# Turning x in two bursts of eight, buffers declared by size, and the last group in halves

## The chip, the cores and the metric

One core of one Trainium2 chip runs the kernel. A core has five engines with a queue of instructions each: TensorE (PE in the profile; its weight loads are PEld), VectorE (DVE), ScalarE (ACT), GpSimd (POOL) and SyncE (SP), and 16 DMA engines that they share. The metric is the device time of one execution in microseconds.

## The reference

A graph layer on 50,000 nodes with 256 features and 25,000 edges, sorted by their target `dst`:

```python
feat = concatenate([x[dst], x[src] - x[dst]], axis=-1)   # 25000 x 512
h = relu(feat @ W1 + b1)                                 # 512 hidden
msg = h @ W2 + b2                                        # 256
out = segment_sum(msg, dst, num_segments=50000)
deg = segment_sum(ones, dst, num_segments=50000)
x = layernorm(x + out / (deg + 1e-8))                    # over the 256 features
```

All of it is float32. A node without an edge only gets `layernorm(x)`.

## The kernel before

The edges lie in 49 groups of 512, and a group in four tiles of 128 edges. Rows of x are fetched by indirect DMAs of GpSimd's queue (`xi` for the targets, `xj` for the sources, 128 rows each), turned by TensorE so that features lie on partitions, and split in two parts, `xt_hi` and `xt_lo`, whose sum is the float32 value. A float32 product is three matmuls: high by high, low by high, high by low. Layer 1 has four output chunks c of 128 hidden units, with four chunks k of 128 inputs each: 12 matmuls of 512 columns for one c. Layer 2 adds six matmuls for each c. The hidden values are split in the same way (`hidden` on ScalarE makes `h_hi` and the rectified value, `split_h` on VectorE makes `h_lo`).

Messages with the same target are summed along the sorted edges by a scan on VectorE (`segment_sums`, two scans of 512 columns), turned back by eight transpositions (`turn_back`), divided by the degree and added to the residual in `hold` (`rows_before_norm`), and normalised: statistics on VectorE, root on ScalarE, scale and shift on VectorE, the affine on ScalarE (`final_row`). The last row of each target is then scattered into the output by an indirect DMA of GpSimd's queue (`scatter`).

Beside that, all 50,000 rows are loaded in 97 blocks of 512 rows, normalised and stored in the "fill" phase, steps -1 to 19; only then may edge rows overwrite their nodes, in the "scatter" phase, steps 20 to 49. `hold` keeps 21 groups for that reason. In step u every engine runs a list written out by hand over c = 0 to 3: TensorE turns group u+1, computes layer 1 of group u, layer 2 of groups u-1 and u, and turns group u-1 back; ScalarE and VectorE split, rectify, normalise blocks and finish group u-2. `rows_before(u)` says how many edge rows are scattered before step u, and `parts` deals a step's rows and blocks out over the four c.

Turned x has two banks of PSUM (`turn[:, k % 2]`), layer 1 two (`l1[:, c % 2]`), layer 2 four. The waits that matter here are in `turn_x`: chunk k of group s needs `xt_lo_done` at 4s + k - 1 (line 522), which says that VectorE has emptied that bank of chunk k-2; and in `layer1`, which at c = 0 needs all four low parts of its group, and at each c the low hidden part of two chunks before. Step 1 of TensorE also waits for the degrees (`cols_ready`, line 572), which VectorE copies out after its list of step 0 (`finish_degrees`).

At the end GpSimd waits for all scatters (lines 382 and 383, 21 waits), and the program closes.

Of the kernel before, what the change touches and what calls it, by code (L numbers as in the profile page):

```python
# [5 lines left out]
F32 = mybir.dt.float32  # L6
# [7 lines left out]
P = 128  # L14
# [38 lines left out]
def rows_before(u):  # L53

    evenly = GROUPS * TILES * (u - FILL_STEPS) // (LAST + 2 - FILL_STEPS)
    return evenly if u > LAST + 1 else min(evenly, TILES * (u - 3))

# [6 lines left out]
def live(s):  # L64

    return 0 <= s < GROUPS
# [8 lines left out]
def gnn_residual_layernorm(nc, x, src, dst, W1, b1, W2, b2, same_dram, carry_dram, out):  # L75
    with ExitStack() as ctx:
# [9 lines left out]

        ident = sb("ident", [P, P], F32)
# [4 lines left out]
        b1_col = sb("b1_col", [P, HC], F32)  # L92
        b2_row = sb("b2_row", [P, FEAT], F32)
        eps = sb("eps", [P, 1], F32)

        hold = sb("hold", [P, HOLD, TILES, FEAT], F32)
        ends_same = sb("ends_same", [1, EROWS], F32)
        carry = sb("carry", [EROWS, 1], F32)

# [22 lines left out]

        take = sb("take", [P, GROUPS, 2 * TILES], I32)
        put = sb("put", [P, GROUPS, TILES], I32)
        inv_deg = sb("inv_deg", [P, GROUPS, TILES], F32)

        xi = sb("xi", [P, 2, TILES, FEAT], F32)
# [5 lines left out]
        same = sb("same", [P, 2, GROUP], BF16)  # L133
        sums = sb("sums", [P, MC, GROUP], F32)
        e_stats = sb("e_stats", [P, 2, TILES, 3], F32)
# [4 lines left out]
        node = sb("node", [P, SLOTS, NODE_ROWS, FEAT], F32)  # L140
        n_stats = sb("n_stats", [P, SLOTS, NODE_ROWS, 3], F32)
# [78 lines left out]
        def step_blocks(u, phase):  # L220
# [5 lines left out]
            return [(b, b % SLOTS, b // SLOTS) for b in range(blocks_before(u), blocks_before(u + 1))]  # L226

        def parts(items):

            cuts = [(len(items) * c + 2) // HC for c in range(HC + 1)]  # L230
            return [items[a:b] for a, b in zip(cuts, cuts[1:])]
# [19 lines left out]
        def _(sp):  # L251
# [44 lines left out]
            for u in range(2, FILL_STEPS):  # L296
                step(u, u % 2, "fill", last_fill=u == FILL_STEPS - 1)
            scatter_steps(step)


        @block.gpsimd
        def _(pool):
# [54 lines left out]
            def step(u, par, phase):  # L357
                gathers = live(u + 2) and not (u < 0)
                blocks = parts(step_blocks(u, phase))
                rows = parts(finished_rows(u, phase))  # L360
                if phase == "fill" and live(u):
                    add_residual(u, par)
                if gathers:
                    gather_start(u + 2, par)
                for c in range(HC):
                    if gathers:
                        gather(u + 2, par, c)
                    if phase == "fill":
# [12 lines left out]
            scatter_steps(step)  # L381
            for slot in range(HOLD):
                pool.wait_ge(scattered[slot], 16 * TILES * len(range(slot, GROUPS, HOLD)))


        @block.scalar
        def _(act):
# [48 lines left out]
            def edge_root(s, par):  # L436
# [3 lines left out]
                    .then_inc(e_root, 1)  # L440

            def final_row(s, t):
                act.wait_ge(e_ready, s + 1)
# [23 lines left out]
            def step(u, par, phase):  # L467
                blocks = parts(step_blocks(u, phase))
                rows = parts(finished_rows(u, phase))
                for c in range(HC):  # L470
# [20 lines left out]
            scatter_steps(step)  # L491
            edge_root(LAST, 0)
            for t in range(TILES):
                final_row(LAST, t)


        @block.tensor
        def _(pe):
# [56 lines left out]
            def turn_back(s, par, half):  # L555

                if half == 0:
                    pe.wait_ge(summed, MC * s + MC)
                bank = l2[:, par, half].rearrange("p (t f) -> p t f", f=FEAT)
                for t in range(2):  # L560
# [6 lines left out]
            def step(u, par, phase):  # L567
# [5 lines left out]
                for c in range(HC):  # L573
                    if live(u + 1):
                        turn_x(u + 1, 1 - par, c)
                    if u < 0 and c == 1:
                        turn_table(3, deg_row)
# [15 lines left out]
        def _(dve):  # L593
# [121 lines left out]
            def segment_sums(s, par):  # L715
# [4 lines left out]
                for m in range(MC):  # L720
# [5 lines left out]
                        .then_inc(summed, 1)  # L726

            def rows_before_norm(s, par, half):

                dve.wait_ge(turned_back, 2 * s + half + 1)  # L730
                dve.wait_ge(residual, s + 1)
                slot = s % HOLD
                bank = l2[:, par, half].rearrange("p (t f) -> p t f", f=FEAT)
                for t in range(2):
# [8 lines left out]
            def edge_stats(s, par):  # L743
                wait(dve, y_done, 2 * s + 2)
                rows = hold[:, s % HOLD]
                for t in range(0, TILES, 2):
                    last = pair_stats(e_stats[:, par, t:t + 2], rows[:, t:t + 2])
                last.then_inc(e_var, 1)

            def edge_scale(s, par):  # L750
# [41 lines left out]
            dve.wait_ge(residual, FILL_STEPS)  # L792
            scatter_steps(step)
            edge_scale(LAST, 0)

# [22 lines left out]
```

## Time and profile before

| | |
|---|---|
| median of 3 runs | 1017.41 us (1016.7 to 1020.44) |
| the profiled execution | 1017.7 us |
| its span | 1015.9 us |
| TensorE busy | 960.7 us (95%), 4715 matmuls |
| VectorE busy | 720.0 us (71%) |
| ScalarE busy | 631.9 us (62%) |
| GpSimd busy | 686.2 us (68%) |
| DMA | 181.04 MB, mean 178 GB/s |

A busy share is an average over the whole span. The ends of matmuls are modelled, so the distance from one start to the next tells more of TensorE than the length of a row does. A wait is put down to the work that ended last before it.

### The profile page before, as it was taken

How to read it: one execution, taken by the hardware profiler on the slowest of the kernel's cores; microseconds unless marked ns; L12 is line 12 of the kernel's file. 1: busy time of each engine (PE TensorE's matmuls, PEld its weight loads, DVE VectorE, ACT ScalarE, POOL GpSimd, SP SyncE). 2: the span in 40 equal slices, each digit the busy share in tenths (PEclk: the TensorE clock that was granted, in tenths of full speed). 3: DMA queues.
4: the chain of work that ended last, by engine and by line, in shares of the span. 5: the costliest groups of instructions: out<-in, count | busy, mean ns of one | idle time of the engine just before them, and what ended most of it. 6: DMA issues, size and time to landing. Idle time of an engine off the chain costs nothing. (4 is left out here: it accounts for less than half of the span.)

```text
span 1015.9 us, 14146 instructions
## 1 busy us (share of the span) xinstructions
PE 960.7 (95%) x4715; PEld 787.0 (77%) x4715; DVE 720.0 (71%) x1335; ACT 631.9 (62%) x1234; POOL 686.2 (68%) x711
## 2 busy tenths in 40 slices
PE   2689999999999999999999999999999999999990
PEld 1578888888888888878888888888888888888880
DVE  5779889889889889866666566565665666656652
ACT  3877777777777777765555555555555555555552
POOL 6557657666566666567777777777777777777624
PEclk9899999999999999999999999999999999999995
DMA  7999899899988988822222332333333333333211
GB/s 233 306 333 305 308 302 314 294 305 302 316 297 311 312 291 303 286 75 73 77 84 84 97 88 90 97 96 92 102 95 94 103 96 97 100 102 98 87 35 51
DMA packets 65557, 181.04 MB, mean 178 GB/s; under 512 B 14245, under 2 KB 22074, under 8 KB 65484
## 3 DMA queue, kind: packets, MB, share of 16 engines
q1 hardware_dynamic: 35416, 108.99, 30.4%
q0 software_dynamic: 28224, 69.34, 23.0%
q10 hardware_dynamic: 1844, 1.81, 0.6%
q8 instruction: 37, 0.61, 0.3%
q14 instruction: 36, 0.29, 0.1%
HBM read 110.91 MB, written 76.94 MB: 185 GB/s over the span
## 5 line engine op out<-in xcount | busy, mean ns | idle before, releaser
L535 PE MATMUL l<-xt_hi,w_hi 128*128 128x512 f32 (+1 forms) x784 | 327.9, 418 | 0.9 <-DVE h_lo L712 0.9
L537 PE MATMUL l<-xt_lo,w_hi 128*128 128x512 f32 (+1 forms) x784 | 311.4, 397 | 0.0
L539 PE MATMUL l<-xt_hi,w_lo 128*128 128x512 f32 (+1 forms) x784 | 308.4, 393 | 0.0
L432 ACT ACTIVATE h_hi<-l,b_col 128x512 fp32r<-128x512 f32 x196 | 134.6, 687 | 268.9 <-PE l L539 268.3
L712 DVE TENSOR_TENSOR h_lo<-l,h_hi 128x512 fp32r<-128x512 f32 x196 | 135.3, 690 | 196.6 <-ACT l L433 196.6
L338 POOL DMA_INDIRECT out_dram<-hold,put x196 | 201.8, 1029 | 80.7 <-issue 54.2
L331 POOL DMA_INDIRECT xi<-in_x_dram,take x196 | 192.5, 982 | 84.4 <-issue 43.9
L331 POOL DMA_INDIRECT xj<-in_x_dram,take x196 | 191.0, 975 | 53.8 <-issue 47.8
L413 ACT ACTIVATE node<-node,n_shift,n_rstd 128x256 f32<-128x256 f32 x294 | 155.1, 594 | 47.7 <-DVE n_shift L648 47.7
L539 PEld LDWEIGHTS l<-xt_hi,w_lo 128*128 128x128 f32 x784 | 148.1, 189 | 35.9
L535 PEld LDWEIGHTS l<-xt_hi,w_hi 128*128 128x128 f32 x784 | 148.8, 190 | 28.9 <-DVE h_lo L712 1.5
L653 DVE TENSOR_TENSOR xt_lo<-turn,xt_hi 128x512 fp32r<-128x512 f32 x196 | 133.4, 681 | 53.3 <-ACT xt_hi L427 53.0
L537 PEld LDWEIGHTS l<-xt_lo,w_hi 128*128 128x128 f32 x784 | 149.1, 190 | 25.4
L549 PE MATMUL l<-h_hi,w_hi 128*128 128x512 f32 (+1 forms) x392 | 159.0, 406 | 0.0
L550 PE MATMUL l<-h_lo,w_hi 128*128 128x512 f32 (+1 forms) x392 | 154.5, 394 | 0.0
L551 PE MATMUL l<-h_hi,w_lo 128*128 128x512 f32 (+1 forms) x392 | 154.2, 393 | 0.0
L427 ACT ACTIVATE xt_hi<-turn 128x512 fp32r<-128x512 f32 x196 | 115.4, 589 | 24.4 <-PE turn L525 22.0
L634 DVE BATCH_NORM_STATS2 n_stats<-node 128x6 f32<-128x512 f32 x194 | 127.9, 701 | 2.3 <-DMA node<-in_x_dram 2.3
L433 ACT ACTIVATE l<-l,b_col 128x512 f32<-128x512 f32 x196 | 127.9, 653 | 0.0
L319 POOL TENSOR_SCALAR node<-node,n_rstd,n_shift 128x256 f32<-128x256 f32 x94 | 52.3, 557 | 99.0 <-DVE n_shift L648 97.6
L723 DVE TENSOR_TENSOR_SCAN sums<-same,sums,l 128x512 f32<-128x512 bf16 x96 | 117.1, 1262 | 0.0
L445 ACT ACTIVATE hold<-hold,e_shift,e_rstd 128x256 f32<-128x256 f32 x196 | 108.8, 597 | 0.4 <-DVE e_shift L756 0.4
(72 smaller groups left out, 890.5 us busy)
## 6 DMA issues: line engine op xcount, KB each, us to landing
node<-in_x_dram SPq DMA_DIRECT2D x97, 512.0 KB, 6.1
out_dram<-node SPq DMA_DIRECT2D x97, 512.0 KB, 4.4
same<-same_dram SPq DMA_DIRECT2D x49, 128.0 KB, 3.3
xi<-in_x_dram,take POOLq DMA_INDIRECT x196, 3.3
xj<-in_x_dram,take POOLq DMA_INDIRECT x196, 3.0
out_dram<-hold,put POOLq DMA_INDIRECT x196, 2.4
hold<-in_L_gnn_W_dram ACTq DMA_DIRECT2D x1, 1024.0 KB, 12.2
hold<-in_L_gnn_W_dram ACTq DMA_DIRECT2D x1, 512.0 KB, 16.7
```

The lines of the kernel that those rows point to most:

```text
L331: nc.gpsimd.indirect_dma_start(rows[:, par, t], None, x, bass.IndirectOffsetOnAxis(ap=take[:, s, first + t:first + t + 1], axis=0))\
L338: nc.gpsimd.indirect_dma_start(out, bass.IndirectOffsetOnAxis(ap=put[:, s, t:t + 1], axis=0), hold[:, s % HOLD, t], None, bounds_check=NOD ...
L413: last = nc.scalar.activation(node[:, slot, r], node[:, slot, r], ACT.Identity, bias=n_shift[:, slot, r:r + 1], scale=n_rstd[:, slot, r:r ...
L432: nc.scalar.activation(h_hi[:, c], l1[:, c % 2], ACT.Relu, bias=b1_col[:, c:c + 1])
L535: nc.tensor.matmul(l1[:, c % 2, cut], w1_hi[:, k, cols], xt_hi[:, par, k, cut], start=(k == 0), stop=False)
L537: nc.tensor.matmul(l1[:, c % 2, cut], w1_hi[:, k, cols], xt_lo[:, par, k, cut], start=False, stop=False)
L539: last = nc.tensor.matmul(l1[:, c % 2, cut], w1_lo[:, k, cols], xt_hi[:, par, k, cut], start=False, stop=(k == KC - 1))
L549: nc.tensor.matmul(l2[:, par, m, cut], w2_hi[:, c, cols], h_hi[:, c, cut], start=(c == 0), stop=False)
L550: nc.tensor.matmul(l2[:, par, m, cut], w2_hi[:, c, cols], h_lo[:, c, cut], start=False, stop=False)
L551: last = nc.tensor.matmul(l2[:, par, m, cut], w2_lo[:, c, cols], h_hi[:, c, cut], start=False, stop=(c == HC - 1))
L653: nc.vector.tensor_tensor(xt_lo[:, par, k], turn[:, k % 2], xt_hi[:, par, k].bitcast(F32), ALU.subtract).then_inc(xt_lo_done, 1)
L712: nc.vector.tensor_tensor(h_lo[:, c], l1[:, c % 2], h_hi[:, c].bitcast(F32), ALU.subtract).then_inc(h_lo_done, 1)
```

## The change

- TensorE turns chunks 0 and 1 of the next group one behind the other at c = 0, and chunks 2 and 3 at c = 2, where it turned one chunk at each c.
- The buffers in SBUF are declared in another order: those whose sizes are multiples of 2 KB come first, the small ones behind them.
- The last group is summed, turned back, added and normalised in two halves of 256 edges each; its turned sums go to the other pair of banks of layer 2.
- The last steps scatter other rows: `rows_before` lets a step take rows of the group before the last finished one, and step 49 has the four rows of the group before the last at c = 1 and those of the last at c = 3.
- The 21 waits for the scatters go from GpSimd's list to SyncE's.

```diff
@@ rows_before(u)
-    return evenly if u > LAST + 1 else min(evenly, TILES * (u - 3))
+    return min(evenly, TILES * max(u - 2, 0)) if u < LAST + 2 else evenly
@@ buffers, in the order in which they are declared
-        ident, w1_hi, w1_lo, w2_hi, w2_lo, b1_col, b2_row, eps, hold, ends_same, carry,
-        take, put, inv_deg, xi, xj, xt_hi, xt_lo, h_hi, h_lo, same, sums, e_stats ... node, n_stats ...
+        w1_hi, w1_lo, w2_hi, w2_lo, hold, xi, xj, xt_hi, xt_lo, h_hi, h_lo, same, sums, node,
+        ident, b2_row, b1_col, eps, ends_same, carry, take, put, inv_deg, e_stats ... n_stats ...
@@ rows of a step, for gpsimd and scalar
-            rows = parts(finished_rows(u, phase))
+        def row_parts(u, phase):
+            rows = finished_rows(u, phase)
+            return parts(rows) if u <= LAST else [[], rows[:-TILES], [], rows[-TILES:]]
@@ end of block.sync, taken from the end of block.gpsimd
+            for slot in range(HOLD):
+                sp.wait_ge(scattered[slot], 16 * TILES * len(range(slot, GROUPS, HOLD)))
@@ block.scalar, end
-            edge_root(LAST, 0)
-            for t in range(TILES):
-                final_row(LAST, t)
+            for half in range(2):
+                last_root(half)
+                for t in range(2 * half, 2 * half + 2):
+                    final_row(LAST, t)
@@ block.tensor, turn_back(s, par, half)
-                if half == 0:
+                if s == LAST:
+                    pe.wait_ge(summed, MC * s + MC * (half + 1))
+                elif half == 0:
                     pe.wait_ge(summed, MC * s + MC)
-                bank = l2[:, par, half].rearrange("p (t f) -> p t f", f=FEAT)
+                if s == LAST:
+                    pe.wait_ge(y_done, 2 * s)
+                bank = l2[:, 1 if s == LAST else par, half].rearrange("p (t f) -> p t f", f=FEAT)
@@ block.tensor, step(u, par, phase)
                 for c in range(HC):
-                    if live(u + 1):
+                    if live(u + 1) and c % 2 == 0:
                         turn_x(u + 1, 1 - par, c)
+                        turn_x(u + 1, 1 - par, c + 1)
@@ block.vector
+            def last_sums(half):
+                if half == 0:
+                    dve.wait_ge(l2_done, HC * LAST + HC)
+                    dve.wait_ge(same_in[0], landed(LAST, 0, 16))
+                    wait(dve, turned_back, 2 * LAST)
+                cut = slice(half * GROUP // 2, (half + 1) * GROUP // 2)
+                before_cut = (half * GROUP // 2 - 1) % GROUP
+                for m in range(MC):
+                    dve.wait_ge(summed, MC * (LAST - 1 + half) + m + 1)
+                    nc.vector.tensor_tensor_scan(
+                        sums[:, m, cut], same[:, 0, cut], l2[:, 0, m, cut], sums[:, m, before_cut:before_cut + 1],
+                        ALU.mult, ALU.add).then_inc(summed, 1)
+            def last_stats(half):
+                dve.wait_ge(y_done, 2 * LAST + half + 1)
+                tiles = slice(2 * half, 2 * half + 2)
+                pair_stats(e_stats[:, 0, tiles], hold[:, LAST % HOLD, tiles]).then_inc(e_var, 1)
+            def last_scale(half):
+                dve.wait_ge(e_root, LAST + half + 1)
...
-            scatter_steps(step)
-            edge_scale(LAST, 0)
+            for u in range(FILL_STEPS, LAST + 1):
+                step(u, u % 2, "scatter")
+            edge_scale(LAST - 1, 1)
+            last_sums(0)
+            last_sums(1)
+            for half in range(2):
+                rows_before_norm(LAST, 0, half)
+                last_stats(half)
+            last_scale(0)
+            last_scale(1)
```

## Rows read from the trace of the kernel before

**Rows 1.** Stretches: us; busy PE, PEld, DVE, ACT, POOL; granted clock; DMA; GB/s
```profile
57.43:77.56 20.13, 20.13 (x94) 16.38 (x93) 13.98 (x28) 13.78 (x30) 9.95 (x12) 0.94 0.95 327
...
77.56:427.10 349.54, 349.54 (x1729) 286.47 (x1728) 312.22 (x648) 268.88 (x559) 226.72 (x243) 1.00 0.90 303
...
1004.92:1015.90 10.98, 0.00 (x0) 0.00 (x0) 0.00 (x0) 0.00 (x0) 0.00 (x0) 0.50 0.01 3
```

**Rows 2.** TensorE in order of time, a later step: start us, us, instruction
```profile
600.94 1.04 PE L563 MATMUL l<-ident,sums 128*128 128x128 f32 x8
...
602.05 0.40 PE L550 MATMUL l<-h_lo,w_hi 128*128 128x512 f32 x1
...
603.22 0.60 PE L525 MATMUL turn<-ident,xi 128*128 128x128 f32 x4
...
603.89 0.40 PE L537 MATMUL l<-xt_lo,w_hi 128*128 128x512 f32 x1
...
620.35 1.03 PE L563 MATMUL l<-ident,sums 128*128 128x128 f32 x8
```

**Rows 3.** TensorE in order of time, steps 0 and 1; last: idle before, releaser
```profile
42.35 1.09 PE L525 MATMUL turn<-ident,xj 128*128 128x128 f32 x4 [5.92 <-DVE xt_lo L653]
...
43.85 0.80 PE L535 MATMUL l<-xt_hi,w_hi 128*128 128x512 f32 x1 [0.42 <-DVE h_lo L712]
...
47.77 0.39 PE L549 MATMUL l<-h_hi,w_hi 128*128 128x512 f32 x1
...
56.66 1.12 PE L525 MATMUL turn<-ident,xi 128*128 128x128 f32 x4 [2.68 <-DVE inv_deg L623]
```

**Rows 4.** VectorE and ScalarE in order of time, step 0
```profile
45.08 0.69 DVE L653 TENSOR_TENSOR xt_lo<-turn,xt_hi 128x512 fp32r<-128x512 f32 x1
...
52.79 0.67 ACT L432 ACTIVATE h_hi<-l,b_col 128x512 fp32r<-128x512 f32 x1
...
54.98 1.30 DVE L634 BATCH_NORM_STATS2 n_stats<-node 128x6 f32<-128x512 f32 x2 [0.24 <-DMA node<-in_x_dram]
...
56.20 0.41 DVE L623 COPY inv_deg<-l 128x98 f32<-128x98 f32 x2
```

**Rows 5.** TensorE and VectorE in order of time, step 20
```profile
437.44 0.50 PE L535 MATMUL l<-xt_hi,w_hi 128*128 128x512 f32 x1 [0.43 <-DVE h_lo L712]
...
437.50 0.69 DVE L653 TENSOR_TENSOR xt_lo<-turn,xt_hi 128x512 fp32r<-128x512 f32 x1
```

**Rows 6.** The last steps in order of time, and waits of line 383
```profile
971.26 0.60 ACT L445 ACTIVATE hold<-hold,e_shift,e_rstd 128x256 f32<-128x256 f32 x1
...
972.66 0.98 POOL L338 DMA_INDIRECT out_dram<-hold,put  x1 [3.65 <-ACT hold L445]
...
991.25 2.45 DVE L723 TENSOR_TENSOR_SCAN sums<-same,sums,l 128x512 f32<-128x512 bf16 x2
...
994.45 1.66 DVE L737 SCALAR_TENSOR_TENSOR hold<-l,inv_deg,hold 128x256 f32<-128x256 f32 x4 [0.75 <-PE l L563]
...
996.14 1.30 DVE L634 BATCH_NORM_STATS2 e_stats<-hold 128x6 f32<-128x512 f32 x2
...
998.22 2.07 ACT L445 ACTIVATE hold<-hold,e_shift,e_rstd 128x256 f32<-128x256 f32 x4 [0.44 <-DVE e_shift L756]
...
1003.93 0.99 POOL L338 DMA_INDIRECT out_dram<-hold,put  x1 [0.30 <-issue]
...
L383 POOLq EVENT_SEMAPHORE  x10: 42/43/4445, 1001.4 to 1006.5; - x10
```

**Rows 7.** The costliest groups: two affine lines of ScalarE | busy us, mean ns
```profile
L413 ACT ACTIVATE node<-node,n_shift,n_rstd 128x256 f32<-128x256 f32 x294 | 155.1, 594 | 47.7 <-DVE n_shift L648 47.7
...
L445 ACT ACTIVATE hold<-hold,e_shift,e_rstd 128x256 f32<-128x256 f32 x196 | 108.8, 597 | 0.4 <-DVE e_shift L756 0.4
```

**Rows 8.** VectorE and TensorE in order of time, an odd step of the fill
```profile
241.28 0.69 DVE L653 TENSOR_TENSOR xt_lo<-turn,xt_hi 128x512 fp32r<-128x512 f32 x1 [0.29 <-ACT xt_hi L427]
...
242.20 0.60 PE L525 MATMUL turn<-ident,xj 128*128 128x128 f32 x4
```

More of the change, by code:

```diff
@@ L84, in sem @@
             return ctx.enter_context(nc.semaphore(name))
-        ident = sb("ident", [P, P], F32)
         w1_hi = sb("w1_hi", [P, KC, HIDDEN], F32R)
@@ L91, in gnn_residual_layernorm @@
         w2_lo = sb("w2_lo", [P, HC, FEAT], F32R)
-        b1_col = sb("b1_col", [P, HC], F32)
-        b2_row = sb("b2_row", [P, FEAT], F32)
-        eps = sb("eps", [P, 1], F32)
         hold = sb("hold", [P, HOLD, TILES, FEAT], F32)
-        ends_same = sb("ends_same", [1, EROWS], F32)
-        carry = sb("carry", [EROWS, 1], F32)
         early = hold[:, HOLD - 6:HOLD - 3].rearrange("p a t f -> p (a t f)")
@@ L121, in gnn_residual_layernorm @@
         tail = hold[0:TAIL, HOLD - 7]
-        take = sb("take", [P, GROUPS, 2 * TILES], I32)
-        put = sb("put", [P, GROUPS, TILES], I32)
-        inv_deg = sb("inv_deg", [P, GROUPS, TILES], F32)
         xi = sb("xi", [P, 2, TILES, FEAT], F32)
@@ L134, in gnn_residual_layernorm @@
         sums = sb("sums", [P, MC, GROUP], F32)
+        node = sb("node", [P, SLOTS, NODE_ROWS, FEAT], F32)
+        ident = sb("ident", [P, P], F32)
+        b2_row = sb("b2_row", [P, FEAT], F32)
+        b1_col = sb("b1_col", [P, HC], F32)
+        eps = sb("eps", [P, 1], F32)
+        ends_same = sb("ends_same", [1, EROWS], F32)
+        carry = sb("carry", [EROWS, 1], F32)
+        take = sb("take", [P, GROUPS, 2 * TILES], I32)
+        put = sb("put", [P, GROUPS, TILES], I32)
+        inv_deg = sb("inv_deg", [P, GROUPS, TILES], F32)
         e_stats = sb("e_stats", [P, 2, TILES, 3], F32)
@@ L138, in gnn_residual_layernorm @@
         e_shift = sb("e_shift", [P, GROUPS, TILES], F32)
-        node = sb("node", [P, SLOTS, NODE_ROWS, FEAT], F32)
         n_stats = sb("n_stats", [P, SLOTS, NODE_ROWS, 3], F32)
@@ L359, in step @@
                 blocks = parts(step_blocks(u, phase))
-                rows = parts(finished_rows(u, phase))
+                rows = row_parts(u, phase)
                 if phase == "fill" and live(u):
@@ L381, in _ @@
             scatter_steps(step)
-            for slot in range(HOLD):
-                pool.wait_ge(scattered[slot], 16 * TILES * len(range(slot, GROUPS, HOLD)))
         @block.scalar
@@ L440, in edge_root, with last_root @@
                     .then_inc(e_root, 1)
+            def last_root(half):
+                act.wait_ge(e_var, LAST + half + 1)
+                tiles = slice(2 * half, 2 * half + 2)
+                nc.scalar.activation(e_std[:, 0, tiles], e_stats[:, 0, tiles, 2], ACT.Sqrt, bias=eps[:, :],
+                                     scale=1.0 / FEAT)\
+                    .then_inc(e_root, 1)
             def final_row(s, t):
-                act.wait_ge(e_ready, s + 1)
+                act.wait_ge(e_ready, s + 1 + (t // 2 if s == LAST else 0))
                 row = hold[:, s % HOLD, t]
@@ L468, in step @@
                 blocks = parts(step_blocks(u, phase))
-                rows = parts(finished_rows(u, phase))
+                rows = row_parts(u, phase)
                 for c in range(HC):
@@ L732, in rows_before_norm @@
                 slot = s % HOLD
-                bank = l2[:, par, half].rearrange("p (t f) -> p t f", f=FEAT)
+                bank = l2[:, 1 if s == LAST else par, half].rearrange("p (t f) -> p t f", f=FEAT)
                 for t in range(2):
@@ L748, in edge_stats @@
                 last.then_inc(e_var, 1)
+            def last_stats(half):
+                dve.wait_ge(y_done, 2 * LAST + half + 1)
+                tiles = slice(2 * half, 2 * half + 2)
+                pair_stats(e_stats[:, 0, tiles], hold[:, LAST % HOLD, tiles]).then_inc(e_var, 1)
+            def last_scale(half):
+                dve.wait_ge(e_root, LAST + half + 1)
+                tiles = slice(2 * half, 2 * half + 2)
+                nc.vector.reciprocal(e_rstd[:, LAST, tiles], e_std[:, 0, tiles]).then_inc(e_inv, 1)
+                dve.wait_ge(e_inv, LAST + half + 1)
+                nc.vector.scalar_tensor_tensor(out=e_shift[:, LAST, tiles], in0=e_stats[:, 0, tiles, 1], scalar=-1.0,
+                                               in1=e_rstd[:, LAST, tiles], op0=ALU.mult, op1=ALU.mult)\
+                    .then_inc(e_ready, 1)
             def edge_scale(s, par):
```

## The prediction

> **What bounds the kernel now.** I read the busy time by stretch first. From 77.56 to 427.10 us TensorE is busy for every microsecond at the full granted clock, while the 16 DMA engines are 0.90 busy and VectorE 312 of 350 us [rows 1]. So TensorE's own stream is the clock of the middle, and another engine counts only where it makes TensorE wait. Next comes the order of TensorE's instructions in one step [rows 2]. The reader is to see how tightly it is packed. From one eight-transposition burst to the next is 620.35 - 600.94 = 19.41 us. Eight transpositions and the matmul behind them take 602.05 - 600.94 = 1.11 us; four and the matmul behind them take 603.89 - 603.22 = 0.67. The difference, 0.44 for four, is 0.11 a transposition, and what is left of the 0.67 is 0.23. A step has 72 matmuls and 24 transpositions, so the usual pace of a matmul is (19.41 - 24 x 0.11) / 72 = 0.233, the same. A change from matmuls to transpositions and back therefore costs hardly anything.
>
> Third I looked for the places where TensorE does wait: at the start [rows 3, 4], at the passage from storing blocks to scattering rows [rows 5], and after the last matmul [rows 6]. The span ends 10.98 us after the last scatter, with no engine busy [rows 1]. These edges are where this change can act.
>
> **The change part by part.** The sum goes against the profiled execution: 1017.7 us, span 1015.9 and 1.8 around it, 0.3 above the median of the three runs (1017.41).
>
> Bursts. Each of 48 steps loses two passages from matmul to transposition. By the 0.67 and 1.11 above (printed to 0.01 us), one costs 0 to 0.01 us: 48 x 2 x 0.005 = **-0.5**, between 0 and -1.0.
>
> What the burst moves is a wait. The turned x has two PSUM banks; k=3 writes the bank of k=1, and waits until VectorE has made the low part of k=1 (L522). Before, that wait stood at c=3; now it stands at c=2, ahead of `layer1(u, 2)` and all that TensorE has behind it. `turn_x` k=1 moves as well, from c=1 to c=0, but its condition (the previous group all split) is one that `layer1` at c=0 has anyway. `layer1` at c=0 and 2 ends 0.44 us later, at c=1 and 3 when it did before.
>
> Start. In step 0 the turning of k=2 waits until 42.35, and `layer1(0, 2)` begins at 43.85 [rows 3]. VectorE ends the low part of k=1 only at 45.08 + 0.69 = 45.77 [rows 4]. With two bursts TensorE stands there until then, turns k=3 in about 0.75 (four at half the granted clock, which it has fallen to) and begins `layer1(0, 2)` near 46.55, 2.7 later. Twelve matmuls take 47.77 - 43.85 = 3.92 there [rows 3] where 12 x 0.233 = 2.80 would be full clock; so 1.1 us goes to the clock, and I let the later ones lose 1.4. They end near 50.75, the two following pieces (six matmuls 1.40, twelve 2.80) near 54.95. ScalarE can take `hidden(0, 3)` at 55.15 where it took it at 52.79 [rows 4]: 2.36 later. VectorE's degree columns, on which step 1 waits, follow; a 0.24 us wait for a block load ahead of them [rows 4] goes, so 56.20 becomes 58.3, and TensorE's 56.66 [rows 3] becomes 58.75: **+2.1**. TensorE has no wait from there to 427, so nothing gives it back. Bounds: if those matmuls run at full clock, +0.8, and if the clock then also stays up through the pause of 2.4 us ahead of step 1 (before, it fell in one of 2.68 [rows 3], and step 1 had a mean of 0.94 over 20.13 us [rows 1]: 2.4 us at half, 1.2 lost), -0.4. If they all run at half clock, +3.3.
>
> Passage. In step 20 `layer1(20, 2)` begins at 437.44. The low part of k=1 ends at 437.50 + 0.69 = 438.19 [rows 5]. Now TensorE waits for it, turns four (0.44), begins at 438.74: 1.3 late, of which 0.44 comes back at c=3: **+0.9**; 0 if a later wait absorbs it.
>
> Ending. The scans start at 991.25 as before. Two scans take 2.45; cut in four they have two more starts, and I allow 2.7, so that they end at 993.95 instead of 993.70. But VectorE's 0.75 us wait for the turning back [rows 6] disappears: the first half is turned during the second half's scans. Two halves of residual and statistics, each half of 1.66 and of 1.30, end at 996.9; the first scale is ready at 997.3, and ScalarE starts there instead of 998.22. A scatter starts 0.8 after its row's normalising ends (972.66 against 971.26 + 0.60), and each takes 0.30 + 0.99 = 1.29 [rows 6]. Before, twelve rows were queued in step 49 at that pace; by the new `rows_before` it is eight, so GpSimd is free in time: first scatter 997.3 + 0.6 + 0.8 = 998.7, fourth 1002.6 instead of 1003.93: -1.3. GpSimd's 21 waits, the last at 1006.5 [rows 6], go to SyncE, where they run beside the close. If the close (9.3 us from there to 1015.9) follows GpSimd's last instruction, it begins after 1002.6 + 1.0 rather than 1006.6: another -1.7. I take **-3.0**; -1.3 if the close needs the landing and its waits too, -3.3 at best.
>
> Buffers by size. No row shows an address. The nearest: ScalarE's 256-column affine has 594 ns in `node` and 597 in `hold` [rows 7], which lie at different distances from a 2 KB boundary by the declared sizes. I take 0, bounded below as a rival. The Trainium skill, "TensorE: Matmul & The Clock Gate", section "Back-to-back issue gap", puts a warm 512-column matmul at 512/2.4 + 2.5 = 216 ns; rows 2 give 233. By the row the move gives 0; were the addresses the whole difference, 3,528 matmuls x 17 ns would take about 60 us off, an estimate from that page that no row supports.
>
> Sum: -0.5 + 2.1 + 0.9 - 3.0 = -0.5, so **1017.2 us**: no change that a measurement of this kernel can tell (about 0.5%, 5.1 us). Its own range adds the ends: -1.0 - 0.4 + 0 - 3.3 = -4.7, 1013.0; and 0 + 3.3 + 0.9 - 1.3 = +2.9, 1020.6.
>
> **The rivals.**
> Slower: the moved wait bites in every odd step of the fill. There k=1's low part ends at 241.28 + 0.69 = 241.97; k=3's burst would begin at 242.20 + 0.44 = 242.64 [rows 8]: 0.67 to spare. Nine steps have that pattern. If the split comes later than that by d, the cost is 9d; it decides (1022.5) at d = 0.6, 1.3 us later than now, and gives 1023. For it: VectorE is 89% busy there. Against: its chain starts from `layer1` at c=1 and 3, which do not move. The Trainium skill, "Perfetto Trace Analysis", section "Matmuls", wants independent groups to rotate through PSUM banks so that emptying one overlaps the next group; filling both banks back to back goes against it. By that rule this rival; the trace bears it out at 42.35 and 437.44 only.
> Faster by addresses: the matmul pace changes with where x and h lie. Each ns is 72 x 49 = 3,528 matmuls, 3.5 us; it decides at 1.4 ns (of 233), and 2 ns give 1010.1. For: nothing in the trace tells why 233. Against: rows 7. The same could go the other way: 1024.
> Faster by the close: if the 9.3 us at the end shrink once GpSimd doesn't wait, half gives 1012.6, all 1008.
> The start isn't delayed: VectorE may be bound there by block loads and not by `hidden`. Then +2.1 drops out: 1015.1.
>
> **How the numbers follow.** The sum as worked 0.58; start not delayed 0.10; odd steps 0.10; addresses faster 0.12, slower 0.04; close shorter 0.06. Faster by over 0.5%: 0.12 + 0.06 = 0.18. Slower: 0.10 + 0.04 = 0.14. Within: 0.68. The range, 1010 to 1021.5, holds the likeliest case and its bounds, the undelayed start, and the mild end of the address case and the shorter close.
>
> **What would show it.** Right: steps of 19.4 us between the bursts of sums as before; one gap of about 2.7 us ahead of k=3's burst near 43 us, and step 1 some 2 us later; one of about 1.3 near 437; no waits for the low part between 80 and 427; the last scatter near 1002.6 plus the shift of the start; a close of 9 us right behind it. Wrong: a matmul pace other than 0.233, odd steps longer than even ones, a close of another length, or step 1 beginning at 56.7.

## The result, and the profile after

| | before | after |
|---|---|---|
| median, measured in turn on one chip | 1018.18 us (4 runs, 1016.7 to 1020.44) | 1009.39 us (4 runs, 1009.0 to 1010.38) |
| ratio, 95% interval | | 0.9906 [0.9892, 0.9919] |
| the profiled execution, its span | 1017.7 us, 1015.9 us | 1009.0 us, 1007.2 us |
| TensorE busy | 960.7 us | 945.7 us |

The kernel became 0.9% faster. I had forecast no change: 1017.2 us, with a range from 1010.0 to 1021.5. The median lies below that range.

I read the two traces against each other at one instruction that every step has, the turning back of the previous group's sums. The cuts below lie at its starts. First the stretches of the kernel after (the columns are those of [rows 1]): a first step's length behind the start of step 1, most of the fill, two single steps of the scatter phase, 25 steps of that phase, and the time behind the last scatter.

```profile
57.74:78.45 20.71, 20.71 (x96) 17.34 (x97) 14.55 (x28) 14.56 (x32) 9.78 (x12) 0.92 0.91 304
78.45:418.57 340.12, 340.12 (x1715) 286.01 (x1714) 310.21 (x645) 265.40 (x553) 224.89 (x242) 1.00 0.90 311
458.74:477.78 19.04, 19.04 (x98) 16.00 (x97) 11.95 (x19) 10.84 (x20) 14.77 (x15) 1.00 0.25 70
477.78:497.67 19.89, 19.24 (x97) 15.92 (x96) 11.96 (x19) 10.35 (x19) 15.32 (x16) 1.00 0.26 77
458.74:945.75 487.01, 478.93 (x2401) 398.74 (x2400) 298.88 (x475) 265.00 (x488) 376.38 (x364) 1.00 0.30 92
998.08:1007.20 9.12, 0.00 (x0) 0.00 (x0) 0.00 (x0) 0.00 (x0) 0.00 (x1) 0.50 0.01 4
```

And the same 1715 matmuls of the fill and the same 25 scatter steps of the kernel before, which are finer cuts than [rows 1] has:

```profile
77.56:424.85 347.29, 347.29 (x1715) 284.52 (x1714) 310.29 (x645) 266.63 (x554) 224.92 (x241) 1.00 0.90 305
464.99:950.50 485.51, 485.51 (x2401) 397.89 (x2400) 299.64 (x475) 265.22 (x488) 365.71 (x367) 1.00 0.31 93
```

Three things are to be seen. In the fill the same instructions take 340.12 us instead of 347.29, with TensorE busy for all of it and the clock at its full level in both: the stream itself is faster (the clock is lower only ahead of that, 0.92 in step 1 and 0.94 in [rows 1]). In the scatter phase nothing is gained: 487.01 against 485.51. But there TensorE is now idle for 487.01 - 478.93 = 8.1 us, where it had no idle time before; steps of 19.0 and of 19.9 us alternate. And the last stretch, in which no engine works, is 9.12 us instead of 10.98 [rows 1]. From the starts of the turning back, the whole balance of the two profiled executions:

| stretch | after minus before | predicted |
|---|---|---|
| to the first turning back (75.30 to 76.20) | +0.9 | +2.1 |
| 18 steps of the fill | -7.2 | a part of -0.5 |
| the two steps of the passage (40.14 to 40.17) | 0.0 | +0.9, and a part of -0.5 |
| 25 steps of the scatter phase | +1.5 | a part of -0.5 |
| the next two steps | -0.7 | 0 |
| the ending (30.48 to 27.21) | -3.3 | -3.0 |
| sum | -8.7 (the spans: 1015.9 to 1007.2) | -0.5 |

Next the instructions of TensorE in order of time, in one step of the kernel after; they answer to [rows 2].

```profile
590.33 0.39 PE L562 MATMUL l<-h_hi,w_hi 128*128 128x512 f32 x1
590.56 0.39 PE L563 MATMUL l<-h_lo,w_hi 128*128 128x512 f32 x1
...
594.18 0.39 PE L552 MATMUL l<-xt_hi,w_lo 128*128 128x512 f32 x1
594.42 1.03 PE L580 MATMUL l<-ident,sums 128*128 128x128 f32 x8
595.21 0.48 PE L562 MATMUL l<-h_hi,w_hi 128*128 128x512 f32 x1
```

From 590.33 to 594.18 lie 17 matmuls: 3.85 / 17 = 0.227 us from start to start, where [rows 2] gave 0.233. That is 2.6% of a matmul; 72 matmuls at 0.006 less are 0.43 a step, and the steps of the fill went from 19.42 to 19.02.

TensorE and VectorE at the start and at the passage, which answer to [rows 3 to 5]:

```profile
41.84 1.09 PE L538 MATMUL turn<-ident,xj 128*128 128x128 f32 x4 [6.29 <-DVE xt_lo L671]
44.57 0.69 DVE L671 TENSOR_TENSOR xt_lo<-turn,xt_hi 128x512 fp32r<-128x512 f32 x1
45.31 1.11 PE L538 MATMUL turn<-ident,xj 128*128 128x128 f32 x4 [2.39 <-DVE xt_lo L671]
46.08 0.77 PE L548 MATMUL l<-xt_hi,w_hi 128*128 128x512 f32 x1
...
49.88 0.40 PE L562 MATMUL l<-h_hi,w_hi 128*128 128x512 f32 x1
...
57.74 1.44 PE L538 MATMUL turn<-ident,xi 128*128 128x128 f32 x8 [2.25 <-DVE inv_deg L641]
...
429.90 0.60 PE L538 MATMUL turn<-ident,xj 128*128 128x128 f32 x4
...
432.17 0.66 PE L538 MATMUL turn<-ident,xj 128*128 128x128 f32 x4 [1.68 <-DVE xt_lo L671]
```

Both moved waits are there: TensorE has turned k=2, stands 2.39 us at the start (2.7 later, I had said) and 1.68 at the passage (1.3) until the low part of k=1 is made, and turns k=3. The places are the predicted ones.

The ending, in order of time, and the waits for the scatters, now on SyncE (fewest, median and most ns of one wait; first and last start); they answer to [rows 6]:

```profile
985.82 2.66 DVE L756 TENSOR_TENSOR_SCAN sums<-same,sums,l 128x256 f32<-128x256 bf16 x4
988.42 0.88 DVE L769 SCALAR_TENSOR_TENSOR hold<-l,inv_deg,hold 128x256 f32<-128x256 f32 x2
...
991.83 1.09 ACT L457 ACTIVATE hold<-hold,e_shift,e_rstd 128x256 f32<-128x256 f32 x2 [1.47 <-DVE e_shift L792]
...
993.24 0.98 POOL L345 DMA_INDIRECT out_dram<-hold,put  x1 [1.15 <-ACT hold L457]
...
997.10 0.98 POOL L345 DMA_INDIRECT out_dram<-hold,put  x1 [0.30 <-issue]
```

```profile
L305 SPq EVENT_SEMAPHORE  x10: 28/28/38437, 960.6 to 999.6; - x10
```

From the start of the scans to the start of the last scatter it is 997.10 - 985.82 = 11.28 us; [rows 6] give 1003.93 - 991.25 = 12.68: -1.4. From that scatter's start to the end of the span it is 10.10, and was 11.97: -1.9.

Last, the queue of GpSimd in the 25 scatter steps: its three kinds of DMA with busy us and mean ns, then the idle time before them and what ended it. The kernel after:

```profile
L345 POOL DMA_INDIRECT out_dram<-hold,put x164 | 178.3, 1087 | 50.0 <-issue 50.0
L338 POOL DMA_INDIRECT xj<-in_x_dram,take x100 | 102.0, 1020 | 30.5 <-issue 24.7 <-ACT hold L457 5.8
L338 POOL DMA_INDIRECT xi<-in_x_dram,take x100 | 97.1, 971 | 30.5 <-issue 26.2 <-ACT hold L457 4.3
```

The kernel before:

```profile
L338 POOL DMA_INDIRECT out_dram<-hold,put x165 | 170.5, 1033 | 50.3 <-issue 47.6 <-ACT hold L445 2.7
L331 POOL DMA_INDIRECT xj<-in_x_dram,take x102 | 99.4, 974 | 31.1 <-issue 26.5 <-ACT hold L445 4.6
L331 POOL DMA_INDIRECT xi<-in_x_dram,take x100 | 97.1, 971 | 38.7 <-issue 22.9 <-PE turn L525 11.0 <-ACT hold L445 4.9
```

Before, GpSimd waited 11.0 us in nine places for TensorE (`PE turn`): it had time to spare. After, that wait is gone, and what is left is 0.30 to 0.31 us between one DMA and the next (111.0 us for 364): GpSimd's queue is never free. Its DMAs have also become longer, by (1087 - 1033) x 164 + (1020 - 974) x 100 ns = 13.5 us. It sets the pace there, and TensorE waits for `xj`. Once in a step one of its DMAs begins while VectorE adds the residual, and takes longer; rows of both engines, and of TensorE waiting, in the kernel after:

```profile
489.90 1.09 PE L538 MATMUL turn<-ident,xj 128*128 128x128 f32 x8 [0.65 <-DMA xj<-in_x_dram,take]
...
639.01 1.22 DVE L724 TENSOR_TENSOR hold<-xi,b_row 128x1024 f32<-128x1024 f32 x1
639.20 1.92 POOL L345 DMA_INDIRECT out_dram<-hold,put  x1 [0.30 <-issue]
641.42 0.99 POOL L338 DMA_INDIRECT xj<-in_x_dram,take  x1 [0.30 <-issue]
...
658.92 1.22 DVE L724 TENSOR_TENSOR hold<-xi,b_row 128x1024 f32<-128x1024 f32 x1
659.58 1.41 POOL L338 DMA_INDIRECT xj<-in_x_dram,take  x1 [0.31 <-issue]
```

The first DMA runs beside the addition for 640.23 - 639.20 = 1.03 us and takes 0.9 longer than its like (1.02); the second for 0.56, and takes 0.4 longer than 0.98. The delay is the overlap less 0.13 in both. (The ends of rows on GpSimd are rough; the starts of the next DMAs, 641.42 for one, say the same.) But overlap alone delays nothing. A DMA that is already running when the addition begins keeps its time, as in the kernel before:

```profile
606.38 1.02 POOL L338 DMA_INDIRECT out_dram<-hold,put  x1 [0.30 <-issue]
606.54 1.22 DVE L706 TENSOR_TENSOR hold<-xi,b_row 128x1024 f32<-128x1024 f32 x1
```

This one overlaps by 0.86 us and takes 1.02. In the 25 steps of the kernel before, every addition found a DMA running, and none of these took more than 1.02; seven additions had another one begin within them that took 1.4 us or more. In the kernel after, one began within the addition in each of the 25 steps, and they took 1.34 to 1.95. So it is the order of the starts that has changed.

### The profile page after: what moved, and what is told of

Read it like the earlier page. It is cut to its first block, busy times and chain, and to the rows that moved or that the text cites. A ratio compares the mean times of both kernels' runs of the same rounds, so it can differ in the third digit from the quotient of the medians.

```text
span 1007.2 us, 14153 instructions
## 1 busy us (share of the span) xinstructions
PE 945.7 (94%) x4715; PEld 790.4 (78%) x4715; DVE 720.0 (71%) x1339; ACT 630.5 (63%) x1235; POOL 698.4 (69%) x711
## 4 chain that ended last, share of the span: by engine, by line
PE 77%; issue 6%; DMA 5%; POOL 4%; ACT 4%; DVE 3%; POOLq 0%; ACTq 0%; SPq 0%; DVEq 0%
PE l L552 15%; PE l L548 15%; PE l L550 15%; PE turn L538 8%; PE l L564 7%; PE l L562 7%; PE l L563 7%; DMA xj<-in_x_dram,take 4%; PE l L580 3%; POOL out_dram L345 2%; POOL xj L338 1%; ACT l L438 1%; POOL xi L338 1%; ACT hold L457 1%; DVE n_stats L652 1%
## 5 line engine op out<-in xcount | busy, mean ns | idle before, releaser
L548 PE MATMUL l<-xt_hi,w_hi 128*128 128x512 f32 (+1 forms) x784 | 315.1, 402 | 0.0
L550 PE MATMUL l<-xt_lo,w_hi 128*128 128x512 f32 (+1 forms) x784 | 306.0, 390 | 0.0
L345 POOL DMA_INDIRECT out_dram<-hold,put x196 | 210.1, 1072 | 74.7 <-issue 57.3
L338 POOL DMA_INDIRECT xj<-in_x_dram,take x196 | 196.6, 1003 | 53.8 <-issue 46.3
L562 PE MATMUL l<-h_hi,w_hi 128*128 128x512 f32 (+1 forms) x392 | 156.5, 399 | 0.0
L563 PE MATMUL l<-h_lo,w_hi 128*128 128x512 f32 (+1 forms) x392 | 152.3, 388 | 0.0
L741 DVE TENSOR_TENSOR_SCAN sums<-same,sums,l 128x512 f32<-128x512 bf16 x94 | 114.7, 1262 | 0.0
```

Of the source, the lines that this page charges most:

```text
L338: nc.gpsimd.indirect_dma_start(rows[:, par, t], None, x, bass.IndirectOffsetOnAxis(ap=take[:, s, first + t:first + t + 1], axis=0))\
L345: nc.gpsimd.indirect_dma_start(out, bass.IndirectOffsetOnAxis(ap=put[:, s, t:t + 1], axis=0), hold[:, s % HOLD, t], None, bounds_check=NOD ...
L548: nc.tensor.matmul(l1[:, c % 2, cut], w1_hi[:, k, cols], xt_hi[:, par, k, cut], start=(k == 0), stop=False)
L550: nc.tensor.matmul(l1[:, c % 2, cut], w1_hi[:, k, cols], xt_lo[:, par, k, cut], start=False, stop=False)
L562: nc.tensor.matmul(l2[:, par, m, cut], w2_hi[:, c, cols], h_hi[:, c, cut], start=(c == 0), stop=False)
L563: nc.tensor.matmul(l2[:, par, m, cut], w2_hi[:, c, cols], h_lo[:, c, cut], start=False, stop=False)
```

## The experiments

What was open: is it the places of the buffers or the bursts that made the matmuls faster; is it the place of the moving operands alone; and is it GpSimd that took the gain of the scatter phase away? "A step of the fill" below is a twelfth of the twelve steps between two starts of the turning back (1152 matmuls and transpositions). Ratios are to the kernel before, run in turn on the same chip.

**The parts alone.** First only the new order of the buffers:

```diff
-        ident, w1_hi, w1_lo, w2_hi, w2_lo, b1_col, b2_row, eps, hold, ends_same, carry, take, put, inv_deg, xi, ...
+        w1_hi, w1_lo, w2_hi, w2_lo, hold, xi, xj, xt_hi, xt_lo, h_hi, h_lo, same, sums, node, ident, b2_row, ...
```

> Only the order of the buffers is changed. If the pace of TensorE hangs on the buffers' addresses, a 512-column matmul starts 0.227 us after the one before it, as in the changed kernel, and not 0.233; steps of the fill take 19.0 us and not 19.4; in the scatter phase GpSimd's queue of gathers and scatters sets steps of some 19.4 us; no new wait at the start. Time some 7 to 10 us below the kernel before: ratio 0.990 to 0.993. If the bursts are behind the pace: 0.233, and the time of before.

Measured: 1017.04 us, 0.9978 [0.9965, 0.9991]. Its twelve steps of the fill and its 25 scatter steps:

```profile
171.66:401.42 229.76, 229.76 (x1154) 190.91 (x1153) 208.25 (x433) 178.54 (x373) 151.27 (x163) 1.00 0.90 309
460.69:948.64 487.95, 481.79 (x2401) 396.55 (x2400) 299.35 (x475) 266.39 (x488) 377.30 (x364) 1.00 0.30 92
```

229.76 / 12 = 19.15 a step, where the kernel before has 19.42 (its row is below): the order alone makes the fill faster. But the whole gains only 2 us, less than I expected, since the scatter phase became slower (487.95 against 485.51, TensorE idle for 6.2). So the order does act on TensorE, and the second half of the gain goes elsewhere.

Only the bursts:

```diff
-                    if live(u + 1):
-                        turn_x(u + 1, 1 - par, c)
+                    if live(u + 1) and c % 2 == 0:
+                        turn_x(u + 1, 1 - par, c)
+                        turn_x(u + 1, 1 - par, c + 1)
```

> Only the two bursts of eight. If addresses make the pace: 0.233 as before, a wait of 2 to 3 us ahead of the second burst of step 0 and one of about 1.3 us in step 20; time 1 to 3 us above the kernel before, ratio 1.001 to 1.003. If the bursts make the pace: 0.227 and a ratio near 0.991.

Measured: 1019.89 us, 1.001 [1.0001, 1.002]: no change, or 1 us slower. Twelve steps of its fill, and of the kernel before:

```profile
174.10:407.14 233.04, 233.04 (x1154) 192.05 (x1152) 208.82 (x433) 179.46 (x373) 151.17 (x163) 1.00 0.90 305
```

```profile
172.40:405.44 233.04, 233.04 (x1153) 190.98 (x1152) 208.23 (x433) 179.37 (x373) 151.24 (x163) 1.00 0.89 303
```

They are equal to 0.01 us: on the old places the bursts give nothing a step, as the prediction had it within its bound. The two moved waits are there by themselves, 2.40 us in step 0 and 1.24 in step 20.

Only the ending, the rows of the last steps and the waits on SyncE (the diff ahead of the prediction without its buffers and its `turn_x` lines):

```diff
+            last_sums(0)
+            last_sums(1)
...
+                sp.wait_ge(scattered[slot], 16 * TILES * len(range(slot, GROUPS, HOLD)))
```

> Only the ending in halves, with its rows per step and SyncE's waits. Pace 0.233. The last scatter starts 1.3 to 1.4 us earlier against the turning back of the group before the last, and the close of some 9 us follows it directly: 3.0 to 3.3 us below the kernel before, ratio 0.997.

Measured: 1014.76 us, 0.9954 [0.9938, 0.9971]. From the last turning back but one to the end of the span it is 3.3 us shorter than before, and the steps are 19.42. In the profiled execution the rest of the gain is in the start, which has the same code as before: the first turning back is at 73.11 instead of 75.30.

And the whole change without the bursts:

```diff
-                    if live(u + 1) and c % 2 == 0:
-                        turn_x(u + 1, 1 - par, c)
-                        turn_x(u + 1, 1 - par, c + 1)
+                    if live(u + 1):
+                        turn_x(u + 1, 1 - par, c)
```

> The changed kernel with x turned four by four again. If addresses make the pace: 0.227; the start gains back the 0.9 us that step 1 came later, and step 20 some 0.8. Then 1 to 2 us below the changed kernel: 1007.5 to 1008.5, ratio 0.989 to 0.990. If GpSimd's queue sets the scatter phase and the earlier release of the rows by the bursts helps it, the time may instead be up to 2 us above the changed kernel. If the bursts make the pace: 0.233 and a ratio of 0.997.

Measured: 1012.19 us, 0.9932 [0.9915, 0.9948], where the change with the bursts has 0.9906 [0.9892, 0.9919]: slower by 2.6 us, though the two intervals just overlap. My first expectation, 1 to 2 us faster, had the sign wrong. The second, up to 2 us slower, put it down to GpSimd's queue, but the steps of the fill are longer themselves. Twelve steps of its fill, and TensorE in order of time behind one burst of four:

```profile
170.99:400.75 229.76, 229.76 (x1153) 191.03 (x1152) 208.20 (x433) 178.44 (x373) 151.22 (x163) 1.00 0.90 308
```

```profile
588.98 0.48 PE L548 MATMUL l<-xt_hi,w_hi 128*128 128x512 f32 x1
589.29 0.39 PE L550 MATMUL l<-xt_lo,w_hi 128*128 128x512 f32 x1
...
591.36 0.39 PE L550 MATMUL l<-xt_lo,w_hi 128*128 128x512 f32 x1
...
592.95 0.39 PE L564 MATMUL l<-h_hi,w_lo 128*128 128x512 f32 x1
```

Nine matmuls from 589.29 to 591.36 take 0.230 each, the next seven, to 592.95, 0.227. On the new places the stream comes back to its best pace only some matmuls after a change from transpositions, so a change costs something; on the old ones there was no better pace to come back to. Two changes less in a step are 19.15 - 19.02 = 0.13, 0.06 each; the nine matmuls at 0.003 more are about 0.03 of that.

**The place of the moving operands.** By the declared sizes, `xt_hi`, `xt_lo`, `h_hi` and `h_lo` all started 32 bytes past a multiple of 64 before, counted from the first buffer, and start at a multiple of 64 after; the weights do so in both. Two kernels put unused bytes ahead of `xt_hi` and behind `h_lo`, 32 and 64:

```diff
+        pad_a = sb("pad_a", [P, 8], F32)      # 16 in the second kernel
         xt_hi = sb("xt_hi", [P, 2, KC, GROUP], F32R)
...
         h_lo = sb("h_lo", [P, HC, GROUP], F32R)
+        pad_b = sb("pad_b", [P, 8], F32)      # 16 in the second kernel
         same = sb("same", [P, 2, GROUP], BF16)
```

> The changed kernel with an unused buffer of 32 bytes ahead of xt_hi and another behind h_lo, so that only the moving operands of the matmuls (xt_hi, xt_lo, h_hi, h_lo) lie 32 bytes further on; all behind them lies 64 bytes further on. If it is the moving operand's place on a 64-byte grid that makes the pace, matmuls of 512 columns go back to 0.233 us in the steady part of a step, and a fill step to 19.4 us. If another buffer's address does (weights, xi and xj, sums, node), they stay at 0.227 and 19.0.

> The same with 64 bytes in place of 32. If a grid of 64 bytes decides, the pace stays at 0.227 and a fill step at 19.0 us. If a coarser place does (the distance from the weights, or from a 2 KB boundary), it changes.

Measured, in a single run each: 1014.39 us with 32 bytes, 1011.75 with 64. Twelve steps of the fill with 32 bytes, then with 64:

```profile
172.29:405.32 233.03, 233.03 (x1153) 191.91 (x1152) 208.75 (x433) 179.33 (x373) 151.76 (x163) 1.00 0.89 304
```

```profile
171.28:400.88 229.60, 229.60 (x1153) 192.04 (x1152) 208.41 (x433) 178.50 (x373) 151.68 (x163) 1.00 0.91 309
```

32 bytes bring the old step of 19.42 back, bursts and all. 64 bytes leave 19.13, most of the gain but not all. The distance from a multiple of 64 is therefore the larger part. Something else adds the last 0.11 a step; with 64 bytes the operands lie otherwise to multiples of 128, but whether it is that was not tried apart. (What is declared behind `h_lo` moved by twice the padding, to the same distance from a multiple of 64.)

**The queue of GpSimd.** A scatter step has eight fetches and six or seven scatters. The first kernel takes exactly six scatters a step and leaves the rest to the last steps; the second keeps the change's rows, and has ScalarE copy the residual instead of VectorE adding it, which leaves b2 out of the edge rows:

```diff
@@ six rows a step, rows_before(u)
-    return min(evenly, TILES * max(u - 2, 0)) if u < LAST + 2 else evenly
+    if u < LAST:
+        return 6 * (u - FILL_STEPS)
+    return {LAST: 176, LAST + 1: 188, LAST + 2: GROUPS * TILES}[u]
@@ the copy, block.scalar, and add_residual left out of VectorE's scatter steps
+            def copy_residual(s, par):
...
+                nc.scalar.activation(hold[:, slot], xi[:, par], ACT.Copy).then_inc(residual, 1)
```

> The changed kernel with other counts of rows per step: six a step from step 20 to 46 (6.5 before), then 14, 12 and 8 in steps 47 to 49, which have no gathers. If GpSimd's queue bounds the scatter phase, 14 of its DMAs a step at 1.34 us are 18.8 us, under TensorE's 19.0: the waits for xj go, the steps that took 19.9 us take 19.0, and 25 steps of 0.4 us come off on the mean: 8 to 10 us below the changed kernel, ratio 0.981 to 0.983. If the waits for xj come from something else (the DMA's landing, ScalarE), the alternation of 19.0 and 19.9 stays and the time stays near 1009.

> The changed kernel with the residual of the scatter phase copied by ScalarE instead of added to b2 by VectorE; b2 is left out of those rows. If VectorE's 1.2 us addition with two operands in SBUF is what holds up GpSimd's DMA once a step (the ones of 1.4 and 1.9 us in the changed kernel's trace), those disappear, a step's 14.5 DMAs take 14.5 x 1.30 = 18.8 us, and the steps of 19.9 go to 19.0: 8 to 10 us below the changed kernel. If not, the long ones stay, and so does the time.

Measured: six rows a step 1000.11 us, 0.9823 [0.9806, 0.9839]; the copy 1000.05 in a single run. Their 25 scatter steps, the even rows first:

```profile
458.25:933.78 475.53, 475.53 (x2402) 400.01 (x2401) 298.76 (x475) 258.70 (x475) 368.84 (x351) 1.00 0.30 92
```

```profile
461.28:936.78 475.50, 475.50 (x2402) 400.01 (x2400) 270.46 (x450) 287.48 (x513) 361.15 (x365) 1.00 0.31 95
```

Both take 475.5 where the change takes 487.0, with TensorE busy throughout: 11.5 us. The copy does it with all of the change's DMAs (x365), by freeing them of the delay; `out_dram` then has a mean of 1017 and `xj` of 969 ns:

```profile
L345 POOL DMA_INDIRECT out_dram<-hold,put x163 | 165.8, 1017 | 52.8 <-issue 45.8 <-ACT hold L464 6.5 <-ACT hold L439 0.6
L338 POOL DMA_INDIRECT xj<-in_x_dram,take x102 | 98.9, 969 | 31.1 <-issue 23.8 <-ACT hold L464 7.3
```

The even rows do it with fewer DMAs, and keep the delay:

```profile
616.03 1.22 DVE L726 TENSOR_TENSOR hold<-xi,b_row 128x1024 f32<-128x1024 f32 x1
616.21 1.90 POOL L340 DMA_INDIRECT xj<-in_x_dram,take  x1 [0.30 <-issue]
```

So it takes both, the count of DMAs and the delay, to make GpSimd the bound. The Trainium skill, "SBUF — State Buffer", section "Who interferes with whom", says that a VectorE instruction with two inputs in SBUF contends with a GpSimd instruction that reads SBUF; these rows agree where the DMA begins within the addition of two SBUF operands (1.92 instead of 1.02 us, none such without the addition); one that was already running showed no delay (606.38).

**Better versions.** On top of the even rows, four by four in steps 0 and 20 alone, where the burst's wait stands; and that with 1,920 unused bytes ahead of the first buffer, so that the large ones start at multiples of 2 KB:

```diff
+                    whole = u in (0, FILL_STEPS)
-                    if live(u + 1) and c % 2 == 0:
+                    if live(u + 1) and (whole or c % 2 == 0):
                         turn_x(u + 1, 1 - par, c)
-                        turn_x(u + 1, 1 - par, c + 1)
+                        if not whole:
+                            turn_x(u + 1, 1 - par, c + 1)
@@ the second kernel also
+        pad_a = sb("pad_a", [P, 480], F32)
         w1_hi = sb("w1_hi", ...)
```

> The version with six rows a step, but in steps 0 and 20 x is turned four by four as in the kernel before. If the moved wait costs what the prediction says, the wait of 2.4 us ahead of k=3 in step 0 and that of step 20 disappear, step 20 takes some 20.1 us and not 20.9, and 1 to 3 us come off the time of the version with six rows: 997 to 999, ratio 0.979 to 0.981. If step 1 waits for the degree columns in any case (2.2 us), the start gives nothing and only step 20's 0.8 us are left: 999.

> The same with an unused buffer of 1,920 bytes declared first, by which the large buffers begin on multiples of 2 KB. If the pace hangs on a grid of 64 bytes alone, nothing changes: 0.227 us, fill steps of 19.0, the same time. If a coarser place matters too, as the cycle of 0.232, 0.226 and 0.229 with 64 bytes of padding suggests, the pace settles sooner, later or elsewhere: fill steps between 18.8 and 19.15, and the time 3 us up to 10 us down.

Measured: 999.09 us, 0.9803 [0.9779, 0.9826], and 999.10, 0.9808 [0.9784, 0.9832]. Both intervals overlap that of the even rows, so the mended edges cannot be told from nothing; step 20 took 20.21 instead of 20.90, but the next one 19.99 instead of 19.23. The fill's steps are 19.02 in both: a start at a multiple of 2 KB adds nothing to one at a multiple of 64.

**The parts again, with GpSimd out of the way.** The even rows without the bursts, and the even rows with the order of the buffers before:

```diff
@@ the one: bursts undone
-                    if live(u + 1) and c % 2 == 0:
-                        turn_x(u + 1, 1 - par, c)
-                        turn_x(u + 1, 1 - par, c + 1)
+                    if live(u + 1):
+                        turn_x(u + 1, 1 - par, c)
@@ the other: the order of the buffers undone
-        w1_hi, w1_lo, w2_hi, w2_lo, hold, xi, xj, xt_hi, ...
+        ident, w1_hi, w1_lo, w2_hi, w2_lo, b1_col, b2_row, eps, hold, ...
```

> The version with six rows a step, with x turned four by four. GpSimd's queue is out of the way, so this is what the bursts are worth on these addresses: 19.15 us a step in place of 19.03 in all of some 46 steps, 5.5 us, less the 1.5 us that step 0 gains back: 4 us above the version with bursts, 1003 to 1005, ratio 0.986. If the bursts are worth nothing: 1000.

> The version with six rows a step and bursts, with the buffers declared as in the kernel before. This is what the addresses are worth once GpSimd is out of the way: 19.42 us a step in place of 19.03, 46 steps, 18 us: 1016 to 1018, ratio near 0.998 to 1.000. If the time stays near 1000, the rows per step made the gain and not the addresses.

Measured: without the bursts 1003.65 us, 0.9845 [0.9828, 0.9863], as expected; with the old order 1015.49, 0.9957 [0.994, 0.9973], a little faster than expected. Their 25 scatter steps:

```profile
459.60:938.26 478.66, 478.66 (x2401) 397.73 (x2400) 300.51 (x475) 258.68 (x475) 371.97 (x351) 1.00 0.30 91
```

```profile
468.17:953.67 485.50, 485.50 (x2402) 400.12 (x2401) 298.79 (x475) 259.01 (x475) 350.00 (x354) 1.00 0.29 90
```

19.15 and 19.42 a step in this phase too, with no wait. By the ratios the order of the buffers is worth 0.9957 - 0.9823 = 0.013 of the time once GpSimd is out of the way, about 14 us, and the bursts 0.002, some 2 us (the steps say 45 x 0.13 less the start's wait of 1.6: 4). The intervals with and without bursts overlap, so for the bursts the steps are the evidence and not the whole times. In the two stretches the faster stream is worth 7.2 + (485.5 - 475.5) = 17.2 us; the change as it was made kept 7.2 - 1.5 = 5.7 of it. The 14 us by the ratios, each uncertain by 0.0016 or so, are somewhat less than 17.2; what lies between was not found.

## Why the prediction was wrong

**Buffers by size: this step failed.** I took 0 for it, from two lines of ScalarE that were equal [rows 7]. These lines measure ScalarE, and say nothing of how TensorE reads its moving operand. The order alone is worth 0.27 us a step of the fill, and 0.40 with the bursts, which is 7.2 us over 18 steps. The rival "faster by addresses" was the case, with a chance of 0.12: it has 3.5 us for each ns of the pace, and decides at 1.4 ns; the pace changed by 6. Its time at 6 ns would have been 1017.2 - 21 = 996, and it came to 1009, as GpSimd held the second half. The estimate from the page "TensorE: Matmul & The Clock Gate" of the Trainium skill, 216 ns and 60 us, was far too much: the trace shows 227 at best. But the question behind it, why 233, was the right one to ask, and I let a row of another engine answer it.

**Bursts: mis-sized.** "A change from matmuls to transpositions and back costs hardly anything" holds on the old places, to 0.00 us a step. I carried it to the new ones, where a change costs 0.06: -0.13 a step instead of -0.01. The bursts are worth something because of the buffers; alone they are worth nothing. I had priced the parts one by one and added them, and these two don't add.

**The scatter phase: no term of the sum, but it spoils the rival's price.** "TensorE's own stream is the clock of the middle" was read from the fill, and in the rival's 3,528 matmuls I carried it over to the scatter phase without looking at the room that GpSimd had there. It was 11.0 us in nine waits, less nine gaps of 0.30 that come anyway: 8.3 us in 25 steps, 0.33 a step, where the faster stream asked for 0.40. And once GpSimd ran without these waits, one of its DMAs began within the addition and was held up in every step, where before that happened in seven, for 13.5 us more. (That the lost waits are what moved the starts there is read from the traces and was not tried apart.) Three DMAs less in the stretch (3.9 us) are 485.5 - 8.3 + 13.5 - 3.9 = 486.8, the 487.0 of the trace: the phase lost 1.5 us instead of gaining 10.

**Start: right in place, a little smaller.** From the turning of k=2 in step 0 to step 1 it is 15.90 us instead of 14.31; over all runs, seven with four by four have 14.1 to 15.1, mean 14.54, and seven with bursts 15.6 to 16.9, mean 16.15. That is +1.6, where I had +2.1 and bounds of -0.4 and +3.3. (By their own terms the bounds would be -0.5 and +3.5: 2.1 - 1.4 - 1.2 for the one, and for the other twelve matmuls at twice 0.233, which lose 2.8 where 1.4 was allowed.) The piece behind the wait, from 46.08 to 49.88, takes 3.80, near the 3.92 of [rows 3], so that 1.0 went to the clock where I had allowed 1.4; the ones behind run at full pace. That the start wouldn't be delayed is refuted.

**Passage: the wait as predicted, its price at the lower bound.** The step with the wait takes 20.93 instead of 20.13, but the next one 19.24 instead of 20.01, where before TensorE had waited 0.36 us for `xj`. The two together take 40.1 to 40.3 us in every version but that with the copy (42.5), with bursts or without, on the old places or the new: 40.14 before and 40.30 with the bursts alone; 40.18 without the bursts and 40.17 after. The prediction's "0 if a later wait absorbs it" is what happened, and the faster stream gained nothing there either.

**Ending: right.** -3.3 against -3.0: the last scatter 1.4 sooner after the scans (1.3 predicted) and the close 1.9 sooner behind it (1.7). The idle close behind the end of the last scatter is still 9.1 us, so that the waits on SyncE run beside it and the close itself is no shorter; the rival of a shorter close is refuted.

**Odd steps of the fill: no stall.** TensorE is busy for all of the 340.12 us, and every step of the fill takes 19.02. The rule that the Trainium skill, "Perfetto Trace Analysis", section "Matmuls", has on rotating banks was borne out at steps 0 and 20 alone, as the trace had shown ahead.

What stays open is how TensorE's reading comes to depend on the place. That 32 bytes in the moving operands' place decide 0.40 us a step is shown by the kernel with 32 bytes; why 64 bytes of padding leave 0.11 a step of it, is not. How busy the other engines are does not explain it: on the old places a step takes 19.42 both in the fill, with VectorE busy for 310 of 347 us and the DMA engines 0.90, and in the scatter phase, with 300 of 486 and 0.31. Of the start, that its length differs by about 2 us between executions with the same code (the first turning back at 75.30 and 73.11 in two of them) is seen but not explained.

## What to carry to other kernels

When an engine is busy without a gap, its time is count times pace, and a change that can touch the pace (here 32 bytes of a buffer's place) is worth a rival of real weight, priced by the engine that it touches. Before adding the gain of a faster stream over a whole kernel, look in each phase at how long the next engine was idle: it is worth at most that idle time there. And try parts together as well as alone, for a part that is worth nothing on one base can be worth something on another.

## What the runs showed of the hardware that was not expected

- Matmuls of 512 columns started every 0.233 us with moving operands 32 bytes past a multiple of 64, and every 0.227 at the multiple of 64, at the same granted clock of 1.00; with 64 bytes more ahead, 19.13 us a step instead of 19.02.
- After a burst of transpositions the matmuls took 0.230 for nine and 0.227 then; one change is worth about 0.06 us.
- An indirect DMA of GpSimd's queue (1.0 us) that begins within an addition of VectorE with two operands in SBUF (1.22 us) takes 1.9 when it begins near the addition's start: the delay is the overlap less 0.13. One that is already running when the addition begins is not longer (1.02 with an overlap of 0.86). With six scatters a step the long DMA began 0.14 to 0.20 us behind the start of the addition in each of 25 steps in a row (616.03 and 616.21 are one).
- No engine works for 9.1 us between the last scatter's end and the end of the span with the waits on SyncE; with them on GpSimd it was 9.3 us from the last wait [rows 6].
